# Decay factors of a Mamba-2 chunk from cumulative sums sent through DRAM, the attention chain one block later, down products two blocks behind

## The edit

The decays are no longer products of TensorE for groups 1 to 7. Two small f32 products give the cumulative sums of `a`, once as 8 rows of 128 (a row for each tile and head) and once as 8 columns. ScalarE copies both out of PSUM; SyncE stores the rows to DRAM and loads them back to all 128 partitions in one broadcast (128x1024 f32). ScalarE then takes Relu of column minus row, 8 times 128x128, and the exponentials of that. The pieces of the attention chain behind it are issued one block later, the down products of the MLP run two blocks behind their gate and up products instead of one, and at the start one set of gram products moves behind the first projection.

```diff
+        cs_rows = nc.dram_tensor("cs_rows", (GROUPS, TILES * H, P), F32, kind="Internal").ap()
+        cs_row = sb("cs_row", [TILES * H, P])
+        cs_col = sb("cs_col", [P, TILES, H])
...
         def ce_of(g):
-            return first_ce if head(g) else ce
+            return first_ce if head(g) else ra[:, 1]
...
+        cs_col_ps, cs_row_ps = WC[:, TILES * H:2 * TILES * H], WC[0:TILES * H, P:2 * P]
...
+            def a_cs(g):
+
+                sp.wait_ge(sem("cs_row_ready"), g)
+                sp.dma_start(cs_rows[g], cs_row[:]).then_inc(cs_stored, 16)
+                sp.wait_ge(cs_stored, g * 16)
+                sp.dma_start(ra[:].rearrange("p t h q -> p (t h q)"),
+                             cs_rows[g:g + 1].rearrange("g r q -> g (r q)").broadcast_to([P, TILES * H * P]))\
+                    .then_inc(cs_loaded, 16)
+
...
             def step(a, b, c):
                 following = a is not None and a + 1 < GROUPS
-                if following:
-                    a_x(a + 1)
+                if a is not None:
+                    a_cs(a)
                 if c is not None and not alone(c):
                     c_t3(c)
                 if following:
+                    a_x(a + 1)
                     a_t1(a + 1)
                 if a is not None:
                     a_t2(a)
...
             def a_tdt(g):
 
+                pool.wait_ge(sem("a_ready"), g + 1)
...
@@ -555,7 +569,6 @@
                     b_copy(b)
                 if a is not None:
                     a_xd(a)
-                    a_scan_in(a)
                     a_tdt(a)
...
             def a_exp(g, n):
 
-                eng.wait_ge(sem("dec_ps_ready"), g * 3 + n + 1)
-                if n == 0:
+                dst = (dec[:, n] if n < TILES else ce_of(g)).rearrange("p h q -> p (h q)")
+                if head(g):
+                    eng.wait_ge(sem("dec_ps_ready"), n + 1)
+                    nc.scalar.activation(dst, dec_bank(n)[:], ACT.Exp).then_inc(sem("exp_ready"), 1)
+                    return
+                eng.wait_ge(sem("fall_ready"), (g - 1) * TILES * H + H * (min(n, 1) + 1))
+                nc.scalar.activation(dst, dst, ACT.Exp, scale=-1.0 if n < TILES else 1.0).then_inc(sem("exp_ready"), 1)
+
+            def a_fall(g, j):
+
+                if j == 0:
+                    eng.wait_ge(cs_loaded, g * 16)
+                    eng.wait_ge(sem("cs_col_ready"), g)
                     prev(g, 2, 2, eng, sem("y_ps_ready"))
-                if n == 2 and not head(g):
-                    eng.wait_ge(sem("decdt_ready"), g * 2 + 2)
-                dst = dec[:, n] if n < TILES else ce_of(g)
-                nc.scalar.activation(dst.rearrange("p h q -> p (h q)"), dec_bank(g, n)[:], ACT.Exp)\
-                    .then_inc(sem("exp_ready"), 1)
+                for h in range(H):
+
+                    nc.scalar.activation(dec[:, j, h], ra[:, j, h], ACT.Relu, bias=cs_col[:, j, h:h + 1], scale=-1.0)                        .then_inc(sem("fall_ready"), 1)
+
+            def a_cs(g):
+
+                eng.wait_ge(sem("cs_ps_ready"), g)
+                nc.scalar.activation(cs_row[:], cs_row_ps, ACT.Copy).then_inc(sem("cs_row_ready"), 1)
+                nc.scalar.activation(cs_col[:].rearrange("p t h -> p (t h)"), cs_col_ps, ACT.Copy)\
+                    .then_inc(sem("cs_col_ready"), 1)
...
 
             A_AT = {0: lambda g: (g == 1 and a_conv(g, 0), a_conv(g, 1)), 1: lambda g: (a_conv(g, 2), a_silu(g, 0)),
                     2: lambda g: (a_silu(g, 1), a_z(g, 0), a_dt(g)),
-                    3: lambda g: (a_silu(g, 2), a_z(g, 1)),
-                    4: lambda g: (a_tok(g), a_exp(g, 0), a_exp(g, 1)), 6: lambda g: (a_exp(g, 2), a_state(g)),
-                    8: lambda g: a_y_hi(g), 9: lambda g: a_sumsq(g, 0), 10: lambda g: a_sumsq(g, 1),
+                    3: lambda g: (a_cs(g), a_silu(g, 2), a_z(g, 1)), 4: lambda g: a_tok(g),
+                    5: lambda g: (a_fall(g, 0), a_fall(g, 1), a_exp(g, 0), a_exp(g, 1), a_exp(g, 2)), 6: lambda g: a_state(g),
+                    8: lambda g: a_y_hi(g), 10: lambda g: (a_sumsq(g, 0), a_sumsq(g, 1)),
                     12: lambda g: a_hi2(g)}
             NEXT_AT = {11: lambda g: a_hi1(g), 13: lambda g: a_conv(g, 0)}
...
             A_AT = {0: lambda g: a_conv(g, 0), 1: lambda g: (a_conv(g, 1), a_dtv(g)),
-                    2: lambda g: (a_conv(g, 2), a_dt(g)), 3: lambda g: a_h0(g),
-                    5: lambda g: (a_dec(g, 0), a_dec(g, 1), a_att(g, 0)), 6: lambda g: a_att(g, 1),
+                    2: lambda g: (a_conv(g, 2), a_dt(g)),
+                    5: lambda g: (a_h0(g), a_dec(g, 0), a_dec(g, 1), a_att(g, 0)), 6: lambda g: a_att(g, 1),
                     7: lambda g: (a_y(g, 0), a_y(g, 1), a_y_top(g)), 8: lambda g: (a_y_scale(g), a_y_lo(g)),
-                    9: lambda g: a_h1(g, 0), 10: lambda g: a_h1(g, 1), 11: lambda g: a_weight(g),
+                    10: lambda g: (a_h1(g, 0), a_h1(g, 1)), 11: lambda g: a_weight(g),
                     12: lambda g: a_lo2(g)}
             NEXT_AT = {8: lambda g: a_stats(g), 9: lambda g: a_center(g), 11: lambda g: a_lo1(g)}
...
-            def a_dec(g, n):
-
-                if n < TILES:
-                    if head(g):
-                        pe.wait_ge(sem("conv_in_ready"), 1 + n)
-                    else:
-                        pe.wait_ge(sem("sz_ready"), g * 2 + n + 1)
-                    pe.wait_ge(sem("ra_ready"), g * 2 + n + 1)
-                else:
-                    pe.wait_ge(sem("exp_ready"), g * 3 + 1)
-                mm(dec_bank(g, n)[:], (below if n < TILES else ones)[:], flat(ra[:, min(n, 1)]), True, True)\
+            def a_dec(n):
+
+                pe.wait_ge(sem("exp_ready"), 1) if n == TILES else pe.wait_ge(sem("conv_in_ready"), 1 + n)
+                pe.wait_ge(sem("ra_ready"), min(n, 1) + 1)
+                mm(dec_bank(n)[:], (below if n < TILES else ones)[:], flat(ra[:, min(n, 1)]), True, True)\
                     .then_inc(sem("dec_ps_ready"), 1)
+
+            def a_cs(g):
+
+                pe.wait_ge(sem("a_ready"), g + 1)
+                a = a_t[:].rearrange("p t h -> p (t h)")
+                mm(cs_row_ps, a, tri[:], True, True)
+                mm(cs_col_ps, tri[:], a, True, True).then_inc(sem("cs_ps_ready"), 1)
 
             def a_att(g, j):
                 if j == 0:
                     pe.wait_ge(sem("tok_ready"), g + 1)
                     pe.wait_ge(sem("xbc_ready"), g * 3 + 3)
+                elif head(g):
+                    pe.wait_ge(sem("exp_ready"), 2)
                 else:
-                    pe.wait_ge(sem("exp_ready"), g * 3 + 2)
+                    pe.wait_ge(sem("sz_ready"), g * 2 + 2)
                 q = slice(j * P, j * P + P)
                 mm(att_bank(g, j)[:], xbc[:, 1, q], xbc[:, 2:6, q], True, True)\
                     .then_inc(sem("att_ps_ready"), 1)
...
             A_AT = {0: lambda g: g > 1 and a_in(g, 1), 1: lambda g: (a_in(g, 2), a_dt(g)), 2: lambda g: a_z(g, 0),
-                    3: lambda g: a_z(g, 1), 4: lambda g: (a_tok(g), a_dec(g, 0), a_dec(g, 1)),
-                    5: lambda g: (a_att(g, 0), a_dec(g, 2)), 6: lambda g: (a_att(g, 1), a_state(g)),
-                    7: lambda g: (a_y(g, 0), a_y(g, 1)), 8: lambda g: a_y_spread(g), 9: lambda g: a_o(g, 0),
-                    10: lambda g: a_o(g, 1)}
+                    3: lambda g: (a_z(g, 1), a_cs(g)), 4: lambda g: a_tok(g),
+                    5: lambda g: a_att(g, 0), 6: lambda g: a_att(g, 1),
+                    7: lambda g: (a_state(g), a_y(g, 0), a_y(g, 1)), 8: lambda g: a_y_spread(g), 10: lambda g: (a_o(g, 0), a_o(g, 1))}
...
                     if b is not None:
                         b_gu(b, f)
-                        if f:
-                            b_down(b, f - 1)
+                        if f >= BEHIND:
+                            b_down(b, f - BEHIND)
                     if a is not None and f in A_AT:
                         A_AT[f](a)
                     if c is not None and f in C_AT:
@@ -1749,7 +1782,8 @@
                     if a is not None and a + 1 < GROUPS and f in NEXT_AT:
                         NEXT_AT[f](a + 1)
                 if b is not None:
-                    b_down(b, FBLK - 1)
+                    for f in range(FBLK - BEHIND, FBLK):
+                        b_down(b, f)
...
-                grams(GATE[0], UP[0])
+                grams(GATE[0])
                 a_in(0, 0)
+                grams(UP[0])
...
+BEHIND = 2
```

More of the change, by code:

```diff
@@ L166, in build @@
         w0 = sb("w0", [P, H])
+        cs_rows = nc.dram_tensor("cs_rows", (GROUPS, TILES * H, P), F32, kind="Internal").ap()
+        cs_row = sb("cs_row", [TILES * H, P])
+        cs_col = sb("cs_col", [P, TILES, H])
         tdt = hn[:].rearrange("p t (h q) -> p t h q", h=H)
         xw = hn[:, 0].rearrange("p (h q) -> p h q", h=H)
-        ce = hn[:, 1].rearrange("p (h q) -> p h q", h=H)
         y = sb("y", [P, H, SEQ])
@@ L289, in z_bank, with dec_bank @@
```

(23 more changed lines are left out.)

## What the kernel has to compute

```python
a = (dt * A)                       # per token and head, never above 0
cs = jnp.cumsum(a, axis=-1)
Ldec = jnp.where(tri, jnp.exp(cs[..., :, None] - cs[..., None, :]), 0.0)
Xdt = Xc * dtc[..., None]
att = jnp.einsum('bchqn,bchkn->bchqk', Cc, Bc) * Ldec
Yd = jnp.einsum('bchqk,bchkp->bchqp', att, Xdt)
...
Yo = jnp.einsum('bchqn,bchpn,bchq->bchqp', Cc, prev, jnp.exp(cs))
...
mlp = silu(h2 @ gate_w.T) * (h2 @ up_w.T) @ down_w.T
```

## The kernel as it stood

| | before |
|---|---|
| median of 3 executions | 780.83 us (780.35 to 781.87) |
| the profiled execution, its own time | 783.21 us |
| its span | 781.5 us |
| PE, busy in the span | 746.2 us (95%) |
| DVE / ACT / POOL, busy in the span | 513.3 / 342.5 / 149.6 us |
| the chain of work that ended last, PE's share | 84% |

### Its profile

One profiled execution on the slowest core, in us unless ns is written; L12 is line 12 of the kernel. 1 busy time (PEld: TensorE's weight loads), 2 busy tenths in 40 slices (PEclk: granted clock), 3 DMA queues, 4 the chain that ended last, 5 costly groups with the idle time before them and its releaser, 6 DMA issues.

```text
span 781.5 us, 14105 instructions
## 1 busy us (share of the span) xinstructions
PE 746.2 (95%) x5626; PEld 533.6 (68%) x5634; DVE 513.3 (66%) x1181; ACT 342.5 (44%) x615; POOL 149.6 (19%) x201
## 2 busy tenths in 40 slices
PE   4999979989999999999999999999999999999985
PEld 3767846668666877588666877578666876667752
DVE  6798877787665757477664767467674767365356
ACT  2653766545623374235623363235633264222221
POOL 2220131105100321104200231103300241001021
PEclk8899999999999999999999999999999999999997
DMA  8970000030203120040202211050201201031001
GB/s 308 386 237 5 2 27 1 1 82 2 55 1 55 55 50 6 1 109 1 55 1 51 60 30 25 1 108 3 55 1 32 77 1 29 1 81 29 28 1 54
DMA packets 60082, 41.12 MB, mean 53 GB/s; under 512 B 45680, under 2 KB 45808, under 8 KB 60016
## 3 DMA queue, kind: packets, MB, share of 16 engines
q1 hardware_dynamic: 60016, 40.22, 18.6%
HBM read 25.01 MB, written 4.19 MB: 37 GB/s over the span
## 4 chain that ended last, share of the span: by engine, by line
PE 84%; DVE 8%; ACT 3%; DMA 2%; issue 1%; SPq 1%; POOL 0%; ACTq 0%; DVEq 0%
PE gu L1447 35%; PE wa L1447 24%; PE acc L1447 18%; PE wc L1447 6%; DVE xbc L1051 2%; DMA weights<-in_w_up 2%; DVE weights L973 2%; ACT weights L617 1%; DVE sg L1189 1%; DVE stats_a L1245 0%; DMA h2t<-xbc 0%; SPq L364 0%; DVE xbc L1177 0%; DVE hn L1251 0%; ACT sg L751 0%
## 5 line engine op out<-in xcount | busy, mean ns | idle before, releaser
L1447 PE MATMUL gu<-h2t,weights 128*128 128x256 f16 x2688 | 312.1, 273 | 1.9 <-DVE h2t L1183 1.0
L1447 PEld LDWEIGHTS gu<-h2t,weights 128*128 128x128 f16 x2688 | 261.9, 98 | 52.1 <-issue 10.3
L1447 PE MATMUL acc<-weights,act 128*128 128x512 f16 x672 | 163.4, 379 | 4.9 <-DVE act L1194 4.9
L1189 DVE SCALAR_TENSOR_TENSOR sg<-gu,bound,sg 128x256 f32<-128x256 f32 x112 | 53.2, 475 | 102.2 <-ACT sg L751 101.4
L751 ACT ACTIVATE sg<-gu,scale_inv 128x256 f32<-128x256 f32 x112 | 53.0, 473 | 146.5 <-PE gu L1447 146.3
L1447 PE MATMUL wa<-ht,weights 128*128 128x256 f16 x912 | 107.3, 275 | 1.3 <-DMA ht<-ra 1.1
L1447 PEld LDWEIGHTS acc<-weights,act 128*128 128x128 f16 x672 | 65.2, 98 | 62.2 <-DVE act L1194 6.9
L1447 PEld LDWEIGHTS wa<-ht,weights 128*128 128x128 f16 x912 | 90.0, 99 | 19.1 <-DMA ht<-ra 1.6
L761 ACT ACTIVATE act<-sg 128x256 f16<-128x256 f32 x112 | 46.6, 416 | 101.0 <-DVE sg L1189 101.0
L1194 DVE TENSOR_TENSOR act<-sg,act 128x256 f16<-128x256 f32 x112 | 49.8, 445 | 54.0 <-ACT act L761 54.0
L1051 DVE SCALAR_TENSOR_TENSOR xbc<-wa,conv_ws,xbc 128x253 f32<-128x253 f32 (+1 forms) x132 | 57.3, 476 | 1.8 <-ACT xbc L664 0.2
(11 more groups left out here) (233 smaller groups left out, 872.6 us busy)
## 6 DMA issues: line engine op xcount, KB each, us to landing
xa<-in_x SPq DMA_DIRECT2D x9, 512.0 KB, 3.6
weights<-in_x SPq DMA_DIRECT2D x7, 512.0 KB, 3.9
out_x<-h SPq DMA_DIRECT2D x14, 256.0 KB, 2.2
weights<-in_w_in SPq DMA_DIRECT2D x5, 512.0 KB, 6.5
weights<-in_w_down SPq DMA_DIRECT2D x3, 768.0 KB, 13.2
weights<-in_w_gate SPq DMA_DIRECT2D x2, 1024.0 KB, 13.6
weights<-in_w_up SPq DMA_DIRECT2D x2, 1024.0 KB, 14.0
weights<-in_w_gate SPq DMA_DIRECT2D x2, 768.0 KB, 14.4
```

Source lines behind the costliest of these rows:

```text
L1189: nc.vector.scalar_tensor_tensor(sg[:, f % 2], GU[f % 2][:, SEQ:2 * SEQ], up_to_act, sg[:, f % 2], ALU.mult, ALU.mult).then_inc(sem("prod_ ...
L1447: return nc.tensor.matmul(dst, left, right, start=start, stop=stop)
```

## Expected

TensorE was taken to bound the kernel where the change acts: 780.8 - 18.1 + 3 + 2 - 3 = 764.7 us, plus 1 us for the first step, gives 766 us, with 761 to 773 in 8 cases of 10.

## On the chip

The kernel now needs 1.6% less time.

The change made the kernel faster: 769.36 us (767.94 to 770.64, 4 executions) against 781.35 us for the kernel before on the same chip, a ratio of 0.9836 with a 95% interval of 0.9818 to 0.9853, or 12.8 us by the ratio (12.0 by the two medians). Differences between whole kernels are given by the ratios from here on. The prediction was 766 us with a range of 761 to 773.

What follows compares the result with a forecast made beforehand.

Steps and rivals of the forecast that it cites:

- TensorE bounds the kernel, so what it no longer does comes off the end: Groups 1 to 7: removing three decay products from TensorE saves 2.58 us a group, 18.1 us in all.
- The new small products, estimated at 0.4 us: TensorE, seven groups: two small f32 products add 0.4 us together in each group, 3 us in all.
- State product ahead of the y products, 0.3 us: TensorE: y products wait for ScalarE's state copy, mostly covered by one y product; adds 0.3 us a group, 2 us.
- 1 us for a first step partly held by other engines: First step: other engines partly hold it, so 1 us is added to the total.
- Down products two blocks behind, 3 us where the weights are still prepared and at the end: During weight preparation and at the end: earlier-ready inputs remove perhaps 3 us of the 4.9 us of waits.
- The other side, a late load that starves TensorE: Seven steps: late broadcast load delays ScalarE's next Silu, starving TensorE 5 us each, 801 us in all; slower given 0.05.

## Review

### Why the prediction was right, and which terms were off

**TensorE bounds the kernel, so what it no longer does comes off the end: right, and the main cause.** The three f32 decay products took 2.57 us in each middle step, and TensorE was busy for 92.95 of 93.00 us. (The prediction called these 93.00 us a whole step; a step is 88.88 us, and TensorE is as full in it.) When three unused products of the same shape were put back on TensorE and all else of the change was kept, the whole gain went: 783.13 us, a ratio of 1.0011 to the kernel before, where the full change has 0.9836, with middle steps of 89.75 us instead of 87.42. Less work on GpSimd and VectorE, which that kernel kept, was worth nothing in a middle step: 89.75 us are the 88.88 of before and 0.86 us for the new products and their order, found below. The decays moved off TensorE, without the two small parts of the change (down products two blocks behind, and the first projection ahead of the gram products of the up weights), took the kernel from 782.05 to 775.81 us (ratio 0.9919), 6.3 of the 12.8 us. The small parts alone brought 2.3 us, and the rest, some 4 us, came only with both together.

**The new small products, estimated at 0.4 us: mis-sized.** The two products that make the cumulative sums took 0.56 us, and the projection ahead of them another 0.09 us (2.71 instead of 2.62 us in the timeline). 0.4 a step was the term; 0.65 was its size.

**State product ahead of the y products, 0.3 us: mis-sized in the other direction, 0.11 us, and the wait behind it was missed.** The timeline of TensorE in the kernel after shows both:

```profile
467.53 1.02 PE L1478 MATMUL wa<-hn,tok 128*128 128x512 f32 x2
468.39 1.99 PE L1478 MATMUL wa<-dec,tok 128*128 128x512 f32 x4
470.22 1.05 PE L1478 MATMUL wa<-ra,hn 128*128 128x128 f32 x8
...
473.96 1.46 PE L1478 MATMUL acc<-weights,act 128*128 128x512 f16 x6
475.51 0.49 PE L1478 MATMUL wa<-tok,ones 128*128 128x128 f32 x2
475.83 1.36 PE L1478 MATMUL gu<-h2t,weights 128*128 128x256 f16 x11
```

The y products hold the stretch from 468.39 to 470.22, 1.83 us instead of 1.72. Then six down products, 1.30 us elsewhere, take 1.55 us to the next start, and the small product of y's largest values takes 0.32 instead of 0.22: 0.35 us in all. The 0.25 of them are a wait, because VectorE's chain from y to the diagonal that this product reads ended only at 475.46 (its last instruction started at 475.17). The other 0.10 are not: the product took 0.32 us with the wait gone, too, and why stays open. The sum of a middle step is then 2.57 - 0.65 - 0.11 - 0.35 = 1.46 us, and 88.88 - 87.42 = 1.46 was measured; the prediction's terms made 1.88. With the unused products in, the 0.25 us ahead of that small product vanished, which is why they cost 2.33 and not 2.57.

**1 us for a first step partly held by other engines: too little.** Step 1, in which ScalarE and VectorE still split weights, became 0.41 us shorter where 1.9 were due. With down products one block behind it was 93.1 us, 2.4 less than before; with two behind, 93.9 to 95.4 us. TensorE now needs `a` itself (the input of the sums, 128x8) one block earlier than it needed what GpSimd made of it, and waits for it; the kernel before did not wait for that. Issuing down products later left TensorE one of them short in that wait, 3.30 us instead of 2.00, and the longer wait was followed by a slower clock. Timeline of TensorE in step 1, kernel after:

```profile
88.66 2.78 PE L1478 MATMUL wa<-ht,weights 128*128 128x256 f16 x24
94.74 0.60 PE L1478 MATMUL wc<-tri,a_t 128*8 128x128 f32 x2 [3.30 <-DVE a_t L1116]
95.26 0.60 PE L1478 MATMUL wc<-a_t,tri 128*128 128x8 f32 x2
95.71 5.11 PE L1478 MATMUL gu<-h2t,weights 128*128 128x256 f16 x24
```

Windows of the same kernel (us, busy by engine, granted clock, DMA share, GB/s):

```profile
92.00:94.70 2.70, 0.00 (x0) 0.00 (x0) 1.69 (x11) 2.42 (x4) 0.00 (x0) 0.81 0.00 0
94.70:97.00 2.30, 2.26 (x11) 1.47 (x12) 1.73 (x3) 1.89 (x4) 2.22 (x2) 0.50 0.03 7
```

And the same place with down products one block behind:

```profile
94.98 0.39 PE L1478 MATMUL wc<-tri,a_t 128*8 128x128 f32 x2 [2.00 <-DVE a_t L1116]
95.30 0.39 PE L1478 MATMUL wc<-a_t,tri 128*128 128x8 f32 x2
95.54 2.78 PE L1478 MATMUL gu<-h2t,weights 128*128 128x256 f16 x24
...
114.47 2.62 PE L1478 MATMUL acc<-weights,act 128*128 128x512 f16 x6 [2.35 <-DVE act L1225]
```

After a wait of 3.30 us the granted clock is 0.50, 1.2 GHz, and the next 24 gate and up products take 5.11 us; after 2.00 us it stays at 2.4 GHz and they take 2.78. The Trainium skill, "TensorE: Matmul & The Clock Gate", section "Loop structure matters more than you think", says that matmuls kept back to back stay at the full clock and that a long wait between them drops it to half; this trace agrees. But the length of the wait does not settle it: with the first projection put back behind the gram products of the up weights, the same wait of 3.29 us was followed by a clock of 1.00, and step 1 took 93.9 us; and with down products one block behind, a wait of 2.35 us further on was followed by one of 0.56 (its six down products took 2.62 us instead of 1.46). The clock's share behind the wait for `a` is 2.7 us: from the first small product to the down product there are 5.92 us (94.74 to 100.66), and 3.18 us at the full clock. With the 3.30 us of the wait that is more than the 1.5 us that step 1 fell short; other waits of the kernel before went away there, 2.46 us for GpSimd among them, one of 2.21 us for VectorE came in, and the rest of the balance was not taken apart.

**Down products two blocks behind, 3 us where the weights are still prepared and at the end: under its size, and half of it in the wrong place.** Taking it back alone cost 4.1 us (773.94 us). By the profiles that is 0.43 us in each middle step, where the prediction expected nothing, 2.3 in step 7 (101.44 against 99.15) and 1.0 at the end; step 1, where the weights are prepared, got 1.9 us shorter by it. It was worth that much only beside the new decays. Beside the old ones, together with the other small part, it brought 2.3 us in all (780.82 against 782.43), and no middle step changed at all. A likely reading is that a good part of its worth pays for ScalarE's 6.7 us of decays in one go and for the later chain. That the two hang together is measured; this reason for it is not shown.

**Not priced: the first projection ahead of the gram products of the up weights.** Put back alone, it cost 2.1 us (771.89 us). The start before and after, timeline of TensorE:

```profile
17.51 1.89 PE L1447 MATMUL acc<-weights 128*128 128x128 bf16 x16 [2.85 <-DMA weights<-in_w_gate]
20.21 1.89 PE L1447 MATMUL acc<-weights 128*128 128x128 bf16 x16 [0.81 <-DMA weights<-in_w_up]
21.90 4.65 PE L1447 MATMUL wa<-ht,weights 128*128 128x256 f16 x24
...
17.23 1.09 PE L1478 MATMUL acc<-weights 128*128 128x128 bf16 x16 [2.50 <-DMA weights<-in_w_gate]
18.40 4.45 PE L1478 MATMUL wa<-ht,weights 128*128 128x256 f16 x24
22.68 1.08 PE L1478 MATMUL acc<-weights 128*128 128x128 bf16 x16
```

The gram products of the up weights waited 0.81 us for their weights, while the projection's inputs were there already; and both sets of gram products ran at a granted clock of 0.50 before and 1.00 after, 1.6 us together. Where the first weights came late, in a second execution of the kernel after, the gain was gone: the next product, dt of group 0, started at 26.55 us, against 23.60 here and 26.38 before. This and the larger worth of the later down products, about 3 us together, made up for most of what the middle steps (0.42 us each beyond the terms) and step 1 took away. That 766 came within 0.5% of 769.36 is thus in part luck: errors of several us on both sides cancelled.

**The other side, a late load that starves TensorE: did not happen.** The load was in some 3 us early in a middle step, the store taking 1.24 us where 2.2 had been allowed. ScalarE was held for 6.7 us where some 6 had been estimated, and no middle step starved for it: even with down products one block behind, the wait for `act` was 0.26 us a step.

### What to carry to other kernels

When an engine is busy for all of a step, price a change by that engine's time first, and prove it by putting dead work of the same shape back. Then ask of every piece that was moved later what now stands ahead of it: a chain that had nothing to spare becomes a wait (0.25 us a step here), and work issued two blocks late is missing in the one step that other engines set, where a 3.3 us wait could cost 2.7 us of clock on top. Parts that look like side issues should be measured with and without the main one: here they were worth 6.5 us beside it and 2.3 us without it.

### What the runs showed of the hardware

A broadcast load of 512 KB could be issued 1.24 us after the store of 4 KB that it waits for, and landed after 3.5 us; 128 partitions reading the same 4 KB were as fast as a load of 512 KB of different data (3.7 us). An f32 product of 128x512 holds TensorE for 0.86 us, four times the 0.216 us of an f16 product (six in 1.30 us). An f32 product that streams 8 columns held it for 0.24 us, little less than the 0.32 us of one that streams 128. The two f32 weight loads of the first, 0.19 us each, span 0.30 us together; that they set its time is an estimate and was not tested.
